# Last block of the weighted values: three passes on split parts in place of one fp32 matmul

**Trace summary.** The page is one execution under the profiler, slowest core; times in us unless marked ns, Lnnn a source line. Parts: engine busy times, 40 slices in busy tenths (PEclk is TensorE's granted clock), DMA queues, the critical chain, the costliest instruction groups (busy, mean ns, idle before and its releaser), DMA issues.

```text
span 1180.8 us, 27065 instructions
## 1 busy us (share of the span) xinstructions
PE 1137.7 (96%) x7456; PEld 1015.9 (86%) x7456; DVE 1014.6 (86%) x2814; ACT 939.7 (80%) x3398; POOL 742.9 (63%) x938
## 2 busy tenths in 40 slices
PE   5689999999999999999999999999999999999997
PEld 4578898898888899999888899999988888988886
DVE  5899988878999977787899997888789999899984
ACT  5677888878888878977888887887788887788873
POOL 5788877767776645654666664665566665665641
PEclk9899999999999999999999999999999999999999
DMA  3763534534232142443322142243322212212111
GB/s 114 227 215 104 173 127 140 193 112 144 95 106 93 63 152 68 147 137 108 109 73 99 32 139 81 90 157 104 126 73 79 93 63 99 90 64 72 42 39 36
DMA packets 79361, 126.27 MB, mean 107 GB/s; under 512 B 5840, under 2 KB 49872, under 8 KB 74352
## 3 DMA queue, kind: packets, MB, share of 16 engines
q1 hardware_dynamic: 78176, 122.31, 31.8%
q10 hardware_dynamic: 816, 1.57, 0.4%
q0 software_dynamic: 224, 0.66, 0.2%
HBM read 87.82 MB, written 36.70 MB: 105 GB/s over the span
## 4 chain that ended last, share of the span: by engine, by line
PE 72%; DVE 18%; issue 5%; ACT 2%; DMA 1%; SPq 0%; DVEq 0%; POOL 0%; ACTq 0%
PE bank_t L677 9%; PE bank_q L546 5%; PE bank_o L548 5%; PE bank_o L546 5%; PE bank_o L547 5%; PE bank_q L548 5%; PE bank_q L547 5%; PE bank_s L546 4%; PE bank_s L548 4%; PE bank_s L547 4%; PE bank_y L714 4%; PE bank_y L716 4%; PE bank_y L715 4%; DVE probs L880 3%; PE bank_q L635 3%
## 5 line engine op out<-in xcount | busy, mean ns | idle before, releaser
L1456 POOL TENSOR_SCALAR probs<-probs,inv_sum 128x256 f32<-128x256 f32 (+3 forms) x512 | 288.0, 572 | 225.5 <-DVE inv_sum L889 225.5
L880 DVE CUSTOM_DVE_ANT_0 probs<-bank_s,maskf,q_scale 128x256 f32<-128x256 f32 (+3 forms) x512 | 277.2, 542 | 29.9 <-PE bank_s L659 28.9
L896 DVE TENSOR_TENSOR pT_lo<-bank_t,pT_hi 128x384 fp32r<-128x384 f32 (+2 forms) x512 | 231.1, 452 | 73.4 <-ACT pT_hi L1253 73.2
L1238 ACT ACTIVATE probs<-probs,exp_bias 128x256 f32<-128x256 f32 (+3 forms) x512 | 284.2, 559 | 5.9 <-DVE exp_bias L880 4.1
L1253 ACT ACTIVATE pT_hi<-bank_t 128x384 fp32r<-128x384 f32 (+2 forms) x512 | 208.7, 408 | 57.1 <-PE bank_t L677 57.0
L677 PE MATMUL bank_t<-idf,probs 128*128 128x128 f32 x1280 | 223.8, 273 | 4.2 <-POOL probs L1456 2.5
L1439 POOL TENSOR_TENSOR rope_a<-rope_a,rope_b 128x512 f32<-128x512 f32 x128 | 165.0, 1289 | 51.9 <-DVE rope_b L815 51.6
L1426 POOL TENSOR_TENSOR q_scale<-q_meansq,neg_half 128x4 f32<-128x4 f32 x128 | 131.3, 1026 | 65.2 <-DVE q_meansq L845 64.1
L714 PE MATMUL bank_y<-wo_sb,oT_hi 128*128 128x256 f32 x512 | 158.7, 310 | 4.0 <-DVE oT_lo L903 3.7
L677 PEld LDWEIGHTS bank_t<-idf,probs 128*128 128x128 f32 x1280 | 154.7, 141 | 7.4 <-issue 3.5
L546 PE MATMUL bank_s<-kt_ring,q_hi 128*128 128x256 f32 (+2 forms) x384 | 150.8, 393 | 1.2 <-DVE exp_bias L880 0.7
(11 more groups left out here) (212 smaller groups left out, 2918.8 us busy)
## 6 DMA issues: line engine op xcount, KB each, us to landing
wq_sb<-wq_split SPq DMA_DIRECT2D x24, 1024.0 KB, 5.2
wo_sb<-wo_split SPq DMA_DIRECT2D x96, 256.0 KB, 2.7
wq_split<-wq_sb SPq DMA_DIRECT2D x8, 1024.0 KB, 5.7
wo_split<-wo_sb SPq DMA_DIRECT2D x32, 256.0 KB, 2.2
kt_ring<-kt_split SPq DMA_DIRECT2D x15, 512.0 KB, 3.4
wkv<-wkv_split SPq DMA_DIRECT2D x6, 1024.0 KB, 5.7
v_cur<-v_split SPq DMA_DIRECT2D x15, 384.0 KB, 2.9
wo_raw<-in_wo SPq DMA_DIRECT2D x32, 128.0 KB, 2.4
```

The source lines that it names most:

```text
L880: dve.tensor_tensor_reduce(probs[:, r, tri(i)], bank_s[i % 2][:, 0:w], maskf[:, S - w:S], scale=q_scale[:, q % 2, i, n % 4:n % 4 + 1], sca ...
L896: dve.tensor_tensor(p_blocks(pT_lo, r, i, w), bank_t[i % 2][:, 0:w * P].rearrange("p (j t) -> p j t", t=P), p_blocks(pT_hi, r, i, w).bitca ...
L1238: act.activation(p, p, ACT.Exp, bias=exp_bias[:, n % 2, i:i + 1], scale=-1.0, accum_out=row_sum[:, n % 2, i:i + 1]).then_inc(exp_done[i], 1)
L1456: pool.tensor_scalar(p, p, inv_sum[:, n % 2, i:i + 1], 1.0, ALU.mult, ALU.mult).then_inc(probs_ready[i], 1)
```

**Starting point.**

| | before |
|---|---|
| median of 3 runs | 1183.92 us |
| profiled execution, its own time | 1182.57 us |
| its span in the profile | 1180.8 us |
| TensorE matmul (PE) busy | 1137.7 us (96%), 7456 instructions |
| TensorE weight load (PEld) busy | 1015.9 us (86%) |
| VectorE (DVE) busy | 1014.6 us (86%), 2814 instructions |
| ScalarE (ACT) busy | 939.7 us (80%), 3398 instructions |
| GpSimd (POOL) busy | 742.9 us (63%) |
| granted TensorE clock | 0.995 of full speed |
| chain that ended last | PE 72%, DVE 18%, issue 5%, ACT 2%, DMA 1% |
| fp32 matmul of the last block (L695) | 256 instructions, median 273 ns |

**Reference program.**

```python
def attn(xn, Wq, Wk, Wv, Wo, q_norm_w, k_norm_w):
    q, k, v = xn @ Wq, xn @ Wk, xn @ Wv            # heads of 128
    q, k = rope(rms_norm(q, q_norm_w)), rope(rms_norm(k, k_norm_w))
    scores = einsum('bhqd,bhkd->bhqk', q, repeat(k, 8)) * 128 ** -0.5
    attn = softmax(where(causal, scores, min))
    out = einsum('bhqk,bhkd->bhqd', attn, repeat(v, 8))
    return out.reshape(b, s, 32 * 128) @ Wo

def ffn(x, w_gating, w_linear):                    # operands cast to fp8 (e4m3)
    return qdot(gelu(qdot(x, w_gating[0])) * qdot(x, w_gating[1]), w_linear)

xn = layernorm(x)
return x + attn(xn, ...) + ffn(xn, ...)
```

**Patch.** The last block of the transposed probabilities is split in two parts like the others (`pT_last` gets a high and a low part; ScalarE writes the high, VectorE the low), v's last block is split, stored and loaded like the other three, and the fp32 matmul becomes three passes of 128 columns.

```diff
-    low = [s[0] in "LT" or (s[0] == "V" and s[2] < NB - 1) for s in slots]
+    low = [s[0] in "LTV" for s in slots]
...
-        return (3 if i == 0 else 2) if kind == "T" else (1 if i == NB - 1 else 2)
+        return 3 if kind == "T" and i == 0 else 2
...
-        v_split = dram("v_split", [NGROUP, P, 2, NB - 1, D])
-        v_last = dram("v_last", [NGROUP, P, D])
+        v_split = dram("v_split", [NGROUP, P, 2, NB, D])
...
-        pT_last = sb("pT_last", [P, 2, P])
+        pT_last = sb("pT_last", [P, 2, 2, P], F32R)
...
-        v_cur = sb("v_cur", [P, 2, NB - 1, D], F32R)
-        v3_cur = sb("v3_cur", [P, D])
+        v_cur = sb("v_cur", [P, 2, NB, D], F32R)
...
                 sp.dma_start(v_cur[:].rearrange("p a j d -> p (a j d)").bitcast(F32),
                              v_split[g].rearrange("p a j d -> p (a j d)")).then_inc(v_in, 16)
-                sp.dma_start(v3_cur[:], v_last[g]).then_inc(v_in, 16)
...
-                elif i < NB - 1:
+                else:
                     for hl, t in ((0, hi), (1, lo)):
                         dst = v_split[g, :, hl, i, :].rearrange("k p d -> p k d")
                         sp.dma_start(dst, groups(t).bitcast(F32)).then_inc(done, 16)
-                else:
-                    sp.dma_start(v_last[g].rearrange("k p d -> p k d"), groups(f)).then_inc(done, 16)
...
-                    pe.wait_ge(v_in, 32 * g)
+                    pe.wait_ge(v_in, 16 * g)
...
-                mm = pe.matmul(bank_o[:, S - P:S], v3_cur[:], pT_last[:, r], start=False, stop=True)
+                mm = three_pass(bank_o[:, S - P:S], v_cur[:, 0, NB - 1], v_cur[:, 1, NB - 1], pT_last[:, 0, r], pT_last[:, 1, r],
+                                False, True)
                 mm.then_inc(out_ready, 1)
...
                 r, w = n % 2, min(i + 1, NB - 1)
+                if i == NB - 1:
+                    dve.tensor_tensor(pT_last[:, 1, r], bank_t[i % 2][:, w * P:(w + 1) * P], pT_last[:, 0, r].bitcast(F32), ALU.subtract)
                 dve.tensor_tensor(p_blocks(pT_lo, r, i, w), bank_t[i % 2][:, 0:w * P].rearrange("p (j t) -> p j t", t=P),
                                   p_blocks(pT_hi, r, i, w).bitcast(F32), ALU.subtract).then_inc(pT_lo_done[i], 1)
...
                 if i == NB - 1:
-                    act.activation(pT_last[:, r], bank_t[i % 2][:, w * P:(w + 1) * P], ACT.Copy)
+                    act.activation(pT_last[:, 0, r], bank_t[i % 2][:, w * P:(w + 1) * P], ACT.Copy)
```

More of the change, by code:

```diff
@@ L375, in load_v @@
                 elif g % KV == 0:
-                    sp.wait_ge(stage_out, stores_before(("V", b, NB - 1)) + 16)
+                    sp.wait_ge(stage_out, stores_before(("V", b, NB - 1)) + 16 * 2)
                 sp.dma_start(v_cur[:].rearrange("p a j d -> p (a j d)").bitcast(F32),
                              v_split[g].rearrange("p a j d -> p (a j d)")).then_inc(v_in, 16)
-                sp.dma_start(v3_cur[:], v_last[g]).then_inc(v_in, 16)
             def store_slot(s):
@@ L964, in act_first @@
                     if hc == 0 and b < B - 1:
-                        dve.wait_ge(stage_out, stores_before(("V", b + 1, NB - 1)) + 16)
+                        dve.wait_ge(stage_out, stores_before(("V", b + 1, NB - 1)) + 16 * 2)
                     dve.scalar_tensor_tensor(act_b[:], gate_t[:, n % 2], 1.0, gate_b[:, n % 3], ALU.add, ALU.mult).then_inc(act_gelu, 1)
@@ L1081, in _ @@
             slot_low(("V", 0, 2))
+            slot_low(("V", 0, 3))
             q_mean_square(3)
@@ L1156, in slot_high @@
                     rest = slice(direct(b) * P, W4)
-                    if kind == "V" and i == NB - 1:
+                    if kind == "T" and i == 0:
                         if b == 0:
[L1159 to L1169, removed]
+                            act.wait_ge(tables_made, 3)
+                            act.activation(kt0_ring[:, 0], bank[:, 0:P], ACT.Copy)
+                        act.activation(f[:, rest], bank[:, rest], ACT.Copy)
+                    if b == 0:
+                        act.activation(first_group(s, 0), bank[:, 0:P], ACT.Copy)
+                    act.activation(hi[:, rest], bank[:, rest], ACT.Copy).then_inc(slot_hi, 1)
                 elif kind == "G":
```

**Predicted.** The prediction took TensorE to bound the kernel: three passes at 0.115 us replace 0.23, adding 0.115 per unit, 14.7 us over 128 units, to 1183.92 for about 1199 us, with little from VectorE, ScalarE or v's transfers; range 1187 to 1240.

**Effect.** The edit cost 1.0% of the run time.

The changed kernel takes 1195.43 us, the median of 4 runs (1194.66 to 1196.86), against 1183.26 us for the kernel before: the ratio is 1.0105, with a 95% interval of 1.0093 to 1.0116, so 12.2 us more, or 0.095 us for each of the 128 units. It is slower, as forecast; the forecast was 1199.

A forecast was written before the change was run, and what follows sets the result against it.

The forecast's parts named there:

- TensorE bounds the steady stretch: Where the change acts, TensorE is busy 199.29 of 200 us, VectorE 178.76, so time from start to start counts.
- The price of a short pass: Split pass of 128 columns on TensorE: 0.115 us each, three taking 0.345 in place of the fp32 matmul's 0.23.
- The reading of the trace that the bound came from: On TensorE, no row loading 128 by 128 four-byte weights follows another in less than 0.11 us.
- The sum, 14.7 us: TensorE's 0.115 us more per unit over 128 units, added to 1183.92 us, giving 1198.6, say 1199.
- VectorE's subtraction: Added 128 by 128 subtraction per unit, 0.21 us, 27 in all, to fit in VectorE's roughly 10% idle time.
- V's larger stores and loads: Transfers of v, 512 KB per group in place of 448, with most of a step of slack: little cost expected.
- The upper rival: Each short split pass on TensorE costs 0.23 us: 0.46 more per unit, 59 in all, 1243 us; three in ten.
- the other side: TensorE's weight loads hide wholly, passes take 0.06 us each, saving 6.4 us: 1177.5 us; faster given 0.10.

**Why the prediction was right.**

The main cause, shown: each of the three split passes of 128 columns costs TensorE about 0.11 us, the pace at which weights of 128 by 128 in four bytes can be loaded, and not the 0.06 us that 128 columns take to stream. The fp32 matmul that they replace needed two such loads; three passes need three. From the first instruction of the last block to the transpose behind the next scores' matmul TensorE took 0.45 us before and 0.56 after, 14.1 us more over 128 units, of which 12.2 us show in the time (1195.43 us against 1183.26). Two passes in place of three gave 9.9 us back (1185.49 us), and so, nearly, did three passes with weights of half the width over the same columns (1186.40 us).

Point by point:

- TensorE bounds the steady stretch, and the time from one start to the next is what counts: right. Its busy time grew by 15.3 us and the span by 12.1.
- The price of a short pass, taken at 0.115 us though no row had the form: right for the sum of three, and right for its reason, the load of weights. The three take 0.29 us and hold the instruction behind them back by 0.05, 0.34 in all against the predicted 0.345. The reading of the trace that the bound came from, that no row with such a load follows another in less than 0.11 us, was too wide: a split pass of 512 columns starts 0.03 us behind a transpose (604.87 to 604.90), and then holds TensorE for 0.31 us (to 605.21) in place of 0.23. It is true of the loads: of those of four-byte weights in the trace of before, none but loads of transposes starts less than 0.11 us after another. With half-width weights the passes went down to 0.06 us each, and with 256 columns in place of 128 the stretch grew only from 0.56 to 0.58 us: it is the load, not the columns. The Trainium skill, page "TensorE: Matmul & The Clock Gate", section "LDWEIGHTS (loading the stationary operand)", says that a load takes time by the columns of the weights, in ns their number over 1.2; that gives an estimate of 107 ns for 128 columns and 53 for 64. This case's traces agree: loads start every 0.11 to 0.12 us, and a load's row shrank by 54 ns with 64 columns.
- The sum, 14.7 us, came out at 12.2. TensorE's own growth was as forecast (14.1 us by this stretch, 15.3 of busy time in the profile); the term missing from the sum is idle time of TensorE that went away, 3.2 us (43.1 to 39.9). It goes with the longer step: in the profiles of the four kernels whose stretch takes 0.45 us TensorE is idle for 43.1 to 44.3 us, in the three with a longer one for 39.9 to 41.1. Some steps had ended on VectorE: TensorE's projection of q waited 16 times for VectorE's low part of q before (6.4 us in all) and 9 times after (4.4), and TensorE's share of the chain that ended last rose from 72% to 86%.
- VectorE's subtraction, 0.21 us a unit and 27 us in all, would fit in: right in the main. Added alone to the kernel before it cost 2.0 us (1184.70 us, ratio 1.0014, interval 1.0005 to 1.0024); taken out of the changed kernel it gave back 0.75 (1194.68 us against 1195.43), within the intervals. The reason given, VectorE's idle time, is about half of it: with the subtraction added alone, 10.2 us of VectorE's waits for TensorE went away, and 11.6 us went because two bf16 instructions, which end 0.28 us after one of GpSimd's, started later and became shorter by as much. The prediction didn't see that. With two passes, or with half-width weights, TensorE's stretch is as long as before and the time stayed 2.75 and 3.7 us above before: the subtraction's 2.0, and up to 1.7 us that no run separates from v's transfers, the clock and scatter.
- V's larger stores and loads cost little: no run undid them alone, but with two passes, where they stay together with the subtraction, all of it came to 2.75 us. The load of one group landed 3.2 us after its issue, against 2.9 and 3.0 for the two loads that it replaces.
- The upper rival, a short split pass as dear as the whole fp32 matmul (0.23 us, 1243 us), and the other side, passes of 0.06 us with the loads hidden (1177.5 us), both fell. The upper one had three chances in ten though its time lay above the range given, 1187 to 1240; the two didn't go together. The other side was half seen: the first of the three passes does hand over after 0.06 us, but the matmul behind the last one pays for it.

**What to carry to other kernels.**

Count loads of weights as well as streamed columns: a split pass is paid by its columns only where its stream is as long as a load, here from about 256 columns on; at 128 columns three passes cost three loads, and the fp32 matmul took as long as two. What an fp32 matmul of 256 columns or more costs no run here shows. For a form that no row shows, take the bound from the closest spacing of loads of the same weights, not of the matmuls' rows, and check the neighbours, since the stall of the last short pass shows at the instruction behind it. Work added to an engine beside the bound can cost far less than its own time: here 26 us of subtractions cost 2.0 and 0.75 us in the two runs that priced them, since VectorE had waits for TensorE, and instructions that ended with GpSimd's, to take them up.

**What the runs showed of the hardware.**

The length of a load's row is not its price: rows of 188 ns (128 columns of weights) follow each other every 0.11 us, and rows of 134 ns (64 columns) as close as every 0.06. A bf16 instruction of VectorE that runs beside GpSimd's `rope_a` ended 0.28 us after it in both kernels shown, whether it had started 0.71 us after it (0.86 us long) or 0.89 (0.67 us long). The pair of instructions of an fp32 matmul of 128 columns takes 0.22 to 0.23 us, the same as two loads in a row, so it may be paced by its loads too; no run tried that.
